# Third attention: the order of TensorE's groups, two row blocks at a time

## The diff under test

The steps of the main loop are taken two at a time. TensorE then issues: scores of steps s and s+1; products with values of steps s-6 and s-5; transposes of step s-2; the pair's first use; transposes of step s-1; the pair's other uses. Where the pair has no use, the transposes of step s-2 stand ahead of the products. ScalarE and VectorE get matching orders. The operations and the buffers are the same ones; the tail behind the last scores keeps its order.

```diff
+C_STEP = [_uses_c(_s) for _s in range(NST + 40)]
+C_PAIR = [C_STEP[_s] + C_STEP[_s + 1] for _s in range(0, NST, 2)]
+C_USES = [("k", 0), ("v", 0), ("m", 0), ("m", 1), ("q", 0)] + [_use for _uses in C_STEP for _use in _uses]
...
 # TensorE
-            for s in range(NST + 40):
-                m, r = divmod(s, RT)
-                if s < NST:
-                    scores_c(s)
-                if 2 <= s < NST + 2:
+            for s in range(0, NST, 2):
+                uses = C_PAIR[s // 2]
+                scores_c(s)
+                scores_c(s + 1)
+                if s >= 2 and not uses:
                     transposes_c(s - 2)
-                if 6 <= s < NST + 6:
+                if s >= 6:
                     values_c(s - 6)
-                if r == 0 and ("k", m + 1) in G_AT:
-                    keys_c(m + 1)
-                if r == 1 and ("q", m + 1) in G_AT:
-                    queries_c(m + 1)
-                for i in _v_chunks(s):
-                    values_to_bank(i)
...
+                    values_c(s - 5)
+                if s >= 2 and uses:
+                    transposes_c(s - 2)
+                for use in uses[:1]:
+                    to_bank(use)
+                if s >= 2:
+                    transposes_c(s - 1)
+                for use in uses[1:]:
+                    to_bank(use)
...
 # ScalarE
+            for s in range(0, NST, 2):
+                uses = C_PAIR[s // 2]
                 m, r = divmod(s, RT)
-                if s < NST:
-                    exp_c(s)
-                if 2 <= s < NST + 2:
+                if r == 2 and m >= 2:
+                    outputs_c(m - 2)
+                exp_c(s)
+                exp_c(s + 1)
+                if s >= 2:
                     weights_c(s - 2)
...
+                for use in uses[:1]:
+                    from_bank(use)
+                if s >= 2:
+                    weights_c(s - 1)
+                for use in uses[1:]:
+                    from_bank(use)
...
 # VectorE
+                if s < NST and s % 2 == 0:
+                    uses = C_PAIR[s // 2]
                     negmax_c(s)
-                if 1 <= s < NST + 1:
-                    recip_c(s - 1)
-                if 1 <= s < NST + 1:
-                    normalise_c(s - 1)
-                if 2 <= s < NST + 2:
+                    negmax_c(s + 1)
+                    normalise_of(s)
+                    recip_c(s)
+                    normalise_c(s)
+                    if s >= 2:
+                        weights_c(s - 2)
+                    recip_c(s + 1)
+                    normalise_c(s + 1)
+                    for use in uses[:1]:
+                        from_bank(use)
+                    if s >= 2:
+                        weights_c(s - 1)
+                    for use in uses[1:]:
+                        from_bank(use)
```

More of the change, by code:

```diff
@@ L142, in _v_chunks, with _uses_c @@
     return []
[L145 to L154, removed]
+def _uses_c(s):
+    m, r = divmod(s, RT)
+    b, w = divmod(m - HP - 1, HP)
+    uses = [("kq"[r:r + 1], m + 1)] * (r < 2 and m + 1 < NC1) + [("v", i) for i in _v_chunks(s)]
+    uses += [("m", m)] * (r == 3 and 2 <= m < 2 * B) + [("o", b * RT + w)] * (r == 3 and 0 <= b < B and w < RT)
+    return uses + [("n", 2 * b + w - 4)] * (r == 3 and 0 <= b < B and w in (4, 5)) + [("g", b)] * (r == 3 and 0 <= b < B and w == 6)
+C_STEP = [_uses_c(_s) for _s in range(NST + 40)]
+C_PAIR = [C_STEP[_s] + C_STEP[_s + 1] for _s in range(0, NST, 2)]
+C_USES = [("k", 0), ("v", 0), ("m", 0), ("m", 1), ("q", 0)] + [_use for _uses in C_STEP for _use in _uses]
 G_AT = {_use: _i for _i, _use in enumerate(C_USES)}
@@ L1242, in _, with to_bank @@
             queries_c(0)
-            for s in range(NST + 40):
-                m, r = divmod(s, RT)
-                if s < NST:
-                    scores_c(s)
-                if 2 <= s < NST + 2:
+            def to_bank(use):
+                kind, i = use
+                if kind == "k":
+                    keys_c(i)
+                elif kind == "q":
+                    queries_c(i)
+                elif kind == "v":
+                    values_to_bank(i)
+                elif kind == "m":
+                    tokens_c(3, "m", i)
+                elif kind == "o":
+                    project_out(i)
+                elif kind == "n":
+                    tokens_c(4, "n", i)
+                else:
+                    logits_d(i)
@@ new lines, in _ @@
+                if s >= 2 and uses:
[6 more added lines that the diff above has]
+                    to_bank(use)
+            for s in range(NST, NST + 40):
+                if s < NST + 2:
+                    transposes_c(s - 2)
+                if s < NST + 6:
+                    values_c(s - 6)
+                for use in C_STEP[s]:
+                    to_bank(use)
@@ L1609, in _, with outputs_c, from_bank @@
                 tokens_c(i)
-            for s in range(NST + 40):
-                m, r = divmod(s, RT)
-                if s < NST:
-                    exp_c(s)
-                if 2 <= s < NST + 2:
-                    weights_c(s - 2)
[L1616 to L1621, removed]
+            def outputs_c(m):
+                b, p = divmod(m, HP)
+                act.wait_ge(c_pv, m + 1)
+                af(O1T[b % 2][:, p, :], OUT1[:], ACT.Copy).then_inc(c_ot, 1)
+            def from_bank(use):
+                kind, i = use
+                if kind == "k":
+                    keys_c(i)
+                elif kind == "m":
+                    tokens_c(i)
+                elif kind == "n":
+                    tokens_d(i)
+            for s in range(0, NST, 2):
+                uses = C_PAIR[s // 2]
+                m, r = divmod(s, RT)
+                if r == 2 and m >= 2:
[3 more added lines that the diff above has]
+                if s >= 2:
+                    weights_c(s - 2)
+                for use in uses[:1]:
[4 more added lines that the diff above has]
+                    from_bank(use)
                 if s in (8, 16, 24):
                     sqrt_c(3, s // 8)
-                if r == 3 and 2 <= m < 2 * B:
-                    tokens_c(m)
+                b, w = divmod(m - HP - 1, HP)
+                if r == 0 and 0 <= b < B and w == 4:
+                    sqrt_c(4, b)
+                if m == NC1 - 1:
+                    for i in range(2 * (r // 2), min(2 * (r // 2) + 2, B - 1)):
+                        high_part(i)
+            for s in range(NST, NST + 40):
+                m, r = divmod(s, RT)
+                if s < NST + 2:
+                    weights_c(s - 2)
+                if r == 1 and m < NC1 + 2:
+                    outputs_c(m - 2)
+                for use in C_STEP[s]:
+                    from_bank(use)
                 b, w = divmod(m - HP - 1, HP)
@@ L1628, in _ @@
                     sqrt_c(4, b)
[L1629 to L1632, removed]
                 if s == NST + 3:
@@ L2188, in _, with from_bank, normalise_of @@
             queries_c(0)
+            def from_bank(use):
+                kind, i = use
+                if kind == "q":
+                    queries_c(i)
+                elif kind == "v":
+                    values_c(i)
+                elif kind == "o":
+                    add_out(i)
+                elif kind == "g":
+                    logits_d(i)
+            def normalise_of(s):
+                m, r = divmod(s, RT)
+                b, w = divmod(m - HP - 2, HP)
+                if (r, w) in ((2, 3), (0, 4)) and 0 <= b < B:
+                    normalise_d(2 * b + w - 3)
             for s in range(NST + 40):
                 m, r = divmod(s, RT)
-                if s < NST:
+                if s < NST and s % 2 == 0:
+                    uses = C_PAIR[s // 2]
                     negmax_c(s)
-                if 1 <= s < NST + 1:
-                    recip_c(s - 1)
-                if 1 <= s < NST + 1:
-                    normalise_c(s - 1)
-                if 2 <= s < NST + 2:
-                    weights_c(s - 2)
[L2199 to L2208, removed]
+                    negmax_c(s + 1)
[3 more added lines that the diff above has]
+                    if s >= 2:
+                        weights_c(s - 2)
+                    recip_c(s + 1)
[5 more added lines that the diff above has]
+                    for use in uses[1:]:
+                        from_bank(use)
+                if NST <= s < NST + 2:
+                    weights_c(s - 2)
+                if s >= NST:
+                    for use in C_STEP[s]:
+                        from_bank(use)
                 if 1 <= m < 2 * B - 1 and m % 2:
@@ L2215, in _ @@
                     stats_d(b * RT + w)
-                if (r, w) in ((2, 3), (0, 4)) and 0 <= b < B:
-                    normalise_d(2 * b + w - 3)
+                if s >= NST:
+                    normalise_of(s)
                 if s == NST - 6:
```

## What the kernel has to compute

```python
q = jnp.einsum('bsf,fhd->bshd', inputs_q, Wq) + bq
k = jnp.einsum('bsf,fhd->bshd', inputs_k, Wk) + bk
v = jnp.einsum('bsf,fhd->bshd', inputs_v, Wv) + bv
q = q / jnp.sqrt(jnp.asarray(depth, q.dtype))
attn = jnp.einsum('bqhd,bkhd->bhqk', q, k)
attn = jax.nn.softmax(attn, axis=-1)
x = jnp.einsum('bhqk,bkhd->bqhd', attn, v)
out = jnp.einsum('bqhd,hdo->bqo', x, Wo) + bo
```

## Where the time went without the edit

| what | value |
| --- | --- |
| time, median of 3 runs | 1887.0 us (1884.87 to 1887.34) |
| the profiled execution's own time | 1887.17 us |
| its span | 1885.4 us |
| TensorE busy, whole span | 1707.2 us (91%) |
| VectorE and ScalarE busy, whole span | 1094.6 us (58%) and 839.3 us (45%) |
| window 1400 to 1500 us: TensorE, VectorE, ScalarE busy | 98.50, 63.97, 46.59 us |
| granted TensorE clock in that window | 1.00 |
| row maximum of a step, VectorE (L2085) | 1.222 us |
| exponential of one head, ScalarE (L1568), two a step | 0.683 us and 0.196 us to read the sum |
| division by the sum, one head, VectorE (L2094) | 0.498 us |
| copy of transposed weights, ScalarE (L1577) / VectorE (L2102) | 0.594 / 0.684 us |
| TensorE's waits from 1100 to 1650 us, as listed | 5.0 + 2.6 + 0.8 us |

### Its profile

How to read it: one execution, slowest core, us unless ns; L and a number is a source line. 1 busy time by engine, 2 the same in 40 slices (tenths; PEclk the granted TensorE clock), 3 DMA queues, 4 the chain that set the end, 5 groups by cost and what they waited for, 6 DMA issues and landing times.

```text
span 1885.4 us, 31335 instructions
## 1 busy us (share of the span) xinstructions
PE 1707.2 (91%) x10796; PEld 1038.0 (55%) x10797; DVE 1094.6 (58%) x2961; ACT 839.3 (45%) x1957; POOL 226.6 (12%) x294
## 2 busy tenths in 40 slices
PE   4898988888888869999994999999999999988999
PEld 1555555533333558999992344444444444457887
DVE  3676677555556372222222887666665766677776
ACT  2788888545555304343431555445443544540000
POOL 0111111003431212111105100000000000010000
PEclk8999999889999859999997999999999999999999
DMA  7687878200000561111115000000000000020001
GB/s 269 226 292 250 277 258 291 74 1 2 1 1 1 188 240 37 36 36 36 36 31 206 15 1 23 1 1 1 1 1 1 0 1 1 12 79 1 1 0 45
DMA packets 55402, 140.10 MB, mean 74 GB/s; under 512 B 5904, under 2 KB 32400, under 8 KB 50800
## 3 DMA queue, kind: packets, MB, share of 16 engines
q1 hardware_dynamic: 51872, 129.20, 19.8%
q0 software_dynamic: 3408, 9.31, 1.7%
HBM read 87.25 MB, written 51.25 MB: 73 GB/s over the span
## 4 chain that ended last, share of the span: by engine, by line
PE 79%; DVE 9%; ACT 6%; issue 4%; DMA 1%; POOL 0%; SPq 0%; DVEq 0%; ACTq 0%; POOLq 0%
PE PS L683 15%; PE PS L1218 9%; PE PS L1086 8%; PE PS L1071 7%; PE PS L1163 6%; PE PS L1173 6%; PE PS L1188 6%; PE PS L890 4%; PE PS L750 3%; PE PS L772 3%; PE PS L1151 3%; PE PS L910 2%; PE PS L783 2%; ACT PTf L1475 1%; DVE nm L2085 1%
## 5 line engine op out<-in xcount | busy, mean ns | idle before, releaser
L1568 ACT ACTIVATE P<-PS,nm 128x512 f32<-128x512 f32 x256 | 173.5, 683 | 312.4 <-DVE nm L2085 312.3
L2085 DVE TENSOR_REDUCE nm<-PS 128x2 f32<-128x1024 f32 x128 | 156.4, 1222 | 91.4 <-PE PS L1163 91.4
L1173 PEld LDWEIGHTS PS<-idf,P 128*128 128x128 f32 x1024 | 110.0, 141 | 106.7 <-issue 103.1
L1805 DVE CUSTOM_DVE_ANT_0 dump<-PS,maskw 128x256 f32<-128x256 f32 (+3 forms) x256 | 114.8, 487 | 92.5 <-PE PS L895 87.3
L1716 DVE CUSTOM_DVE_ANT_0 SN<-PS,SR 128x128 f32<-128x128 f32 (+3 forms) x256 | 115.2, 488 | 86.7 <-PE PS L754 86.6
L1086 PEld LDWEIGHTS PS<-xT,W1c 128*128 128x128 f32 x1248 | 148.3, 195 | 4.3 <-ACT xT L1528 2.4
L1086 PE MATMUL PS<-xT,W1c 128*128 128x128 f32 x1248 | 148.8, 279 | 1.8 <-ACT xT L1528 1.8
L1173 PE MATMUL PS<-idf,P 128*128 128x128 f32 x1024 | 139.8, 279 | 10.0 <-ACT PTb L1577 8.6
L1163 PE MATMUL PS<-K,Q 64*128 64x512 f32 x512 | 145.5, 645 | 0.8 <-DVE Q L2073 0.8
L1071 PE MATMUL PS<-EW,hT 128*128 x624 | 141.4, 380 | 1.3 <-DVE ysb L1995 1.3
L890 PE MATMUL PS<-QP,KP 32*128 32x128 f32 (+3 forms) x512 | 107.5, 493 | 36.4 <-ACT PTf L1475 33.4
(11 more groups left out here) (256 smaller groups left out, 2955.8 us busy)
## 6 DMA issues: line engine op xcount, KB each, us to landing
SR<-rel SPq DMA_DIRECT2D x16, 1024.0 KB, 7.6
rel<-EN SPq DMA_DIRECT2D x15, 1024.0 KB, 4.8
SR<-rel SPq DMA_DIRECT2D x16, 768.0 KB, 5.7
rel<-EN SPq DMA_DIRECT2D x15, 768.0 KB, 4.0
SR<-rel SPq DMA_DIRECT2D x16, 512.0 KB, 4.5
EW<-in_fc1T SPq DMA_DIRECT2D x8, 1024.0 KB, 12.5
EW<-in_fc2T SPq DMA_DIRECT2D x8, 1024.0 KB, 12.8
rel<-EN SPq DMA_DIRECT2D x15, 512.0 KB, 3.9
```

The costliest lines, as they stand in the source:

```text
L1173: last = nc.tensor.transpose(TR1[j][:, c * P:c * P + P], P1[s % 4][:, j, c * P:c * P + P], idf[:])
L1568: last = af(P1[s % 4][:, j, :], PD[s % 2][:, j, :], ACT.Exp, bias=nm1[:, s % 4, j:j + 1], accum_out=sm1[:, s % 4, j:j + 1])
L2085: v.tensor_reduce(nm1[:, s % 4, :], PD[s % 2][:], AX.X, ALU.max, negate=True).then_inc(c_max, 1)
```

## Expected

The prediction took TensorE to bound the changed stage, about 1044 to 1680 us. About 35 us gained from fewer changes of form, against 5 us lost in waits, gave 1857 us, range 1845 to 1875.

## Measured

The edit saved 1.2% of the run time.

The change made the kernel 1.2% faster: 1864.96 us median of 4 runs (1863.04 to 1865.12), against 1887.17 us of the kernel before in the same rounds. The ratio is 0.9878, with a 95% interval of 0.9865 to 0.989. The profiled execution took 1864.87 us, its span is 1863.1 us.

A forecast was written before the change was run, and what follows sets the result against it.

The forecast's parts named there:

- The stage is bound by TensorE: From about 1044 to 1680 us TensorE is busy 96 to 99 us of each 100; only dead time can be gained.
- A pair with two projections saves 0.6 us: TensorE's changes of form fall from eight to three; 0.6 us less for each of 53 such pairs.
- the nine pairs with one use: Pairs of steps in the stage with a single use, forecast to save 0.4 us each.
- Every change of form costs alike: On TensorE, each change between 64 rows, 64 columns and the whole array costs roughly 0.1 to 0.15 us.
- The second transposes wait 5 us more for the copies: Two pairs without any projection and some seven with a short use lose 0.5 to 1.1 us each: 5 us.
- a projection in between hides the copies: ScalarE's copy ends 6.0 us after the pair's start, TensorE arrives at 6.7 us, so nothing is lost.
- the pair's own chain: Before the second transposes: scores 1.2, maximum 1.2, exponentials 2 x 1.5, copy 0.6, together 6.0 us.
- The stages behind keep the gain: Stages after the changed one are bound by TensorE too and keep the gain.

## Looking back

### Why the prediction was right, and where a term was off

The main cause of the measured 22 us is that groups of one form now stand side by side, so that TensorE changes less often between matmuls on 64 rows, on 64 columns and on the whole array. TensorE's groups in the stage (its length less the time in which TensorE waits) took 598.2 us in place of 636.7, 38.5 us less; 14.7 us more of waits took a part of that back.

This is shown from both sides. With the change in place and only the order of scores and products undone (scores, products, scores, products), the waits stayed about as long (27.3 us against 29.2), the groups took 621.6 us, and the kernel 1887.45 us, ratio 1.0003 (0.9983 to 1.0023). That this is the time of before is chance: the groups were still 15.1 us shorter than before, and 12.8 us more of waits ate that. And in the kernel before, with no pairs and only the products moved ahead of the transposes so that these stand next to the projections, the waits were those of before (14.2 us against 14.5), the groups took 613.0 us, and the kernel 1868.94 us, ratio 0.9891 (0.9862 to 0.9921).

What a change of form does can be seen in the weight loads of the kernel after (timeline; PEld is the weight load, in brackets how long it had been idle):

```profile
1299.84 0.30 PEld L1165 LDWEIGHTS PS<-K,Q 64*128 64x128 f32 x4 [0.76 <-issue]
1299.84 1.99 PE L1165 MATMUL PS<-K,Q 64*128 64x512 f32 x8
...
1300.38 0.19 PEld L1165 LDWEIGHTS PS<-K,Q 64*128 64x128 f32 x2 [0.23 <-issue]
...
1307.99 0.30 PEld L1165 LDWEIGHTS PS<-K,Q 64*128 64x128 f32 x4 [0.17 <-issue]
...
1314.00 0.14 PEld L1175 LDWEIGHTS PS<-idf,P 128*128 128x128 f32 x1 [0.24 <-issue]
1314.43 1.04 PE L1175 MATMUL PS<-idf,P 128*128 128x128 f32 x8
```

The first scores behind a projection get their weights only when they start, after 0.76 us without a load. Inside the joined scores, and in the transposes behind a projection, a load comes after 0.23 or 0.24 us, while the matmuls before it still run: the transposes' first load starts 0.43 us ahead of its matmul. Behind transposes, which load weights of their own to their end, this gap doesn't tell a change from none (0.17 us ahead of the scores at 1307.99); there only the distances do. The Trainium skill, "TensorEngine Tiling (Array Packing)", section "Tiling Modes", "Key Properties", says that "Changing tiling mode (not just tile) drains the TensorE". The rows behind projections agree with it: the gap is 0.76 us at a change of form and 0.24 us without one. That it is a drain inside the engine is the page's word; the runs show the order and the time.

Point by point:

- The stage is bound by TensorE, so only dead time between its groups can be gained: right. The instructions are the same, and the stage fell from 651.2 to 627.4 us.
- A pair with two projections saves 0.6 us, 35 us in all: the mechanism was right, the size too small. Such a pair measured 9.29 us in place of 10.02, which is 0.73 us. Times 53 pairs, and with 0.4 us for the nine pairs with one use as forecast, that would be 42 us; the groups of the stage measured 38.5 us less, and 41.6 without the 3.1 us that they lost at a lower clock (last section).
- Every change of form costs alike, 0.1 to 0.15 us: only right on average (0.73 us for five, 0.146 each). A pair with two projections took 10.02 us before (eight changes), 9.62 with only the products moved ahead of the transposes (six), 9.42 with the scores joined too (five), and 9.29 with the products joined as well (three). With the scores and the products issued in turn and the rest joined it took 9.65, also at five. So it counts which groups stand side by side: transposes with their projection save 0.20 us, two scores 0.20, two products 0.15, and the two blocks of transposes and projection nothing (5.50 us together, 2 x 2.74 apart).
- The second transposes wait 5 us more for the copies, all of it in nine pairs with a short use or none: the mis-sized term. TensorE's waits in the stage rose by 14.7 us. The forecast's own prices, 0.5 to 1.1 us for each of nine pairs, span 4.5 to 10 us, and it took the low end. That a projection in between hides the copies held in the pair from 1307.99 us (ScalarE's copy ended 5.71 us after the start, forecast 6.0, and the second transposes came after 6.44, forecast 6.7), but not early in the stage: between 1050 and 1165 us the transposes of six pairs with a projection in between waited 7.0 us. In two of them no products stood behind the scores yet, so that TensorE came earlier; in the other four the copies came later. The step counted only the pair's own chain (scores, maximum, exponentials, copy) and left out what else stands in it. Here is the largest wait, in one of the two pairs without a use, from the timeline of the kernel after:

```profile
1064.24 1.00 DVE L2096 SCALAR_TENSOR_TENSOR X<-YP,gpair,X 128x256 f32<-128x256 f32 x2
...
1065.61 0.99 DVE L2096 SCALAR_TENSOR_TENSOR X<-YP,gpair,X 128x256 f32<-128x256 f32 x2
...
1066.98 2.34 DVE L2130 TENSOR_REDUCE nm<-PS 128x2 f32<-128x1024 f32 x2
...
1068.22 0.69 ACT L1588 ACTIVATE P<-PS,nm 128x512 f32<-128x512 f32 x1 [6.21 <-DVE nm L2130]
...
1070.88 0.61 ACT L1597 ACTIVATE PTb<-PS 128x512 f32<-128x512 f32 x1
...
1071.64 1.51 PE L1175 MATMUL PS<-idf,P 128*128 128x128 f32 x8 [3.30 <-ACT PTb L1597]
```

  VectorE now combines the expert outputs of two steps in a row (L2096 twice) ahead of two row maxima, so the exponentials start 4.76 us after the pair's scores (1063.46), and the copy after both of them; the same combining stands ahead of the maxima in the four pairs above. In a pair with two projections (1307.99) the same distance was 2.44 us. The square root for the tokens' normalisation, and the table load of 1.28 us behind it, put the exponentials off in a like way (3.74 us behind the scores at 1299.84); there the transposes waited 1.08 us, until 1307.00.
- That these waits are lost time, not idle time that costs nothing, is borne out by a run in which ScalarE copied the first transposes between the two exponentials and VectorE ahead of its divisions: 10.0 us of the waits went, but waits for the shared bank came in their place, 12.7 us more in all, and the stage grew by 13.3 us, the kernel to 1882.33 us.
- The stages behind keep the gain: right, 206.5 us before and after.

The sum by the measured terms: 41.6 us gained, 14.7 us waited and 3.1 us at a lower clock leave 23.8 us, which is what the stage shows. The profile after also reached the stage 1.5 us later. The gain was forecast 7 us too low and the losses 13 us too low, so it is in part luck that the time came out only 8 us above the forecast.

The swap without pairs got the same stage, 627.2 us, with hardly other waits than before. So pairing, on top of that swap, buys shorter groups and pays them back in waits.

### What to carry to other kernels

On an engine that is never idle, look at the distance from a group's start to the next one's start, beside the same group in other company: matmuls that use part of the array and those that use all of it should stand in blocks of their kind, and each pair of neighbours has to be measured, as some joins give nothing. Try the cheapest reordering first; here one swap without new schedules on other engines gave as much as the pairs. When steps are fused, recount each chain with all that the other engines do in between, since work that was spread over two steps now stands in a row.

### What the runs showed of the hardware that was not expected

After the two longest waits of the stage TensorE was slower for a few microseconds. Windows of the kernel after, behind the 3.30 us wait that ended at 1071.64:

```profile
1073.00:1076.20 3.20, 3.20 (x11) 1.20 (x10) 2.87 (x7) 0.00 (x0) 0.00 (x0) 0.61 0.00 0
1076.20:1080.00 3.80, 3.80 (x21) 1.94 (x20) 3.35 (x9) 1.82 (x5) 0.00 (x0) 1.00 0.00 0
```

The granted clock was 0.61 of full speed there, that is mostly the lower of the two levels, 1.2 GHz, and 1.00 right behind. The two scores from 1073.08 to 1076.19 took 3.11 us in place of 1.92, the transposes ahead of them 1.44 in place of 0.99. Behind the 2.86 us wait at 1150.92 it was 1.87 us for the transposes and 2.51 for the scores. Together that is 3.1 us beyond the waits themselves. Not every longer wait was followed by that: the transposes behind a wait of 2.37 us (at 1639.78) took 1.06 us as usual, and the clock stayed at 1.00. The wait's length alone doesn't decide it: with the change but the two products of a pair apart, a wait of 2.36 us for the same transposes ended at 1645.24, and the two scores from 1646.24 on took 3.61 us at a granted clock of 0.53.
